# A macaron block on one core: half of a layer norm's writes moved ahead of the gates on ScalarE, and pieces of attention work shifted between recurrence steps

## The chip, the cores and the metric

The kernel runs on one core of a Trainium2 chip. The core has a matrix engine (TensorE, PE in the profile; PEld are its weight loads), a vector engine (VectorE, DVE), an activation engine (ScalarE, ACT), a general engine (GpSimd, POOL) and a queue engine that only starts transfers here (SyncE, SP). Each engine executes its own instruction stream strictly in the order in which it is written and meets the others at semaphores. PE writes to PSUM, eight banks of 128 x 512 float32. The metric is the time of one execution on the device, in microseconds (us); less is better.

## The reference

The input x has shape (8, 1024, 256). Three layers follow one another, each fed by a layer norm of x and added to x:

```python
x = x + 0.5 * ffn(layernorm(x))      # the same weights in both ffn layers
x = x + attn(layernorm(x))
x = x + 0.5 * ffn(layernorm(x))

def ffn(x):                          # a recurrence over the first axis, 8 steps, all 1024 tokens at once
    for xt in x:
        ft = sigmoid(xt @ wf.T + c @ uf.T + bf)
        it = sigmoid(xt @ wi.T + c @ ui.T + bi)
        gt = tanh(xt @ wc.T + c @ uc.T + bc)
        c = ft * c + it * gt
    return tanh(x @ wo.T + c @ uo.T + bo)

def attn(x):                         # 16 heads of width 16; k = rmsnorm(x) per head, v = -(x @ W.T)
    for t in range(1024):            # gated delta rule, q = k
        S = S * lam
        S = S + beta * outer(k[t], v[t] - k[t] @ S)
        o[t] = k[t] @ S
    return layernorm(x @ W.T + o) * w + b
```

## The kernel before, in words

The 1024 tokens are cut into 8 blocks of 128. The first ffn layer (object `ff`, tag f1) takes a block through the 8 steps t = 0 to 7 of its recurrence, and the second ffn layer (`fg`, tag f2) does the same later. A step has 24 matmul instructions of 128 x 128 in the program: 12 with the input (the list `XMM`) and 12 with the state `cst` (`CMM`), 8 of each for the two sigmoid gates and 4 for the tanh gate; the trace counts each as two, since a float32 matmul is two passes. In the second stage there is one PSUM bank for the sigmoid gates and one for the tanh gate, whatever the step, so the input matmuls of step t+1 wait in `pe_step` until ScalarE has read the sigmoid gates of step t (`fi_read`, sigmoids at L462), and those of the tanh gate until it has read that one (`g_read`, L469). VectorE makes f*c (L484), i*g (L488) and the new state (L490).

The attention layer is worked in chunks. Its preparation (keys, values, Gram matrices, a triangular inverse, and `ta` units that apply the inverse, L868) is cut into pieces with names, and the table `PERIOD` says behind which of four parts of a step each piece stands; `(2, "ta1ab")` is the first half of unit 1 of the block two before this one. All engines read the same table, each executing its own share of a piece (matmuls on PE, copies on ScalarE and VectorE). `CLOSE` does the same for the end of a block. In the table `g1` is a Gram matrix (PE L704, then ScalarE L753 and VectorE L630), `lt` and `kt` are transposes (L665, L684), `inv` is VectorE's part of the inverse (L790, L793).

The attention's state is carried through 64 hops (`HOPS`), one per ffn step, from the step numbered 49 on. In a hop PE computes with the state (`hop_states_pe`, L1058), ScalarE copies the result (`hop_act`, L1084), PE forms the update (L1075), and ScalarE and VectorE write the new state `zbd` (L1092, L1099); the next hop waits for both.

The numbered steps: 0 to 47 are the solo stage (`first_*`, blocks 0 to 5 of ff, no hops). From 48 on (`second_*`) come blocks 6 and 7 of ff with hops, steps 64 to 127 are the second ffn layer, and hops end at step 112. The preparation pieces run out at about step 84, so that from there to step 112 a step holds the recurrence and a hop alone.

What comes back from the hops is finished per block n (0 to 7), in the post work, whose first step is 57 + 8n, `u` counting from there. At u = 1 VectorE scales the output and takes statistics; at u = 2 it works out the coefficients of the layer norm `ln3`, twelve short operations in a row ending with L95, which raises the semaphore `found`. At u = 3, that is t = 4, ScalarE applies them to 8 tiles (L107), and POOL multiplies and adds (L1165, L1167). At u = 5 VectorE does statistics and coefficients for the norm in front of the second ffn layer, and at u = 6, that is t = 7, ScalarE applies these (L107 again, into `xn`). `post_act(act, i, half)` issues half 0 (tiles 0 to 3) or half 1 (tiles 4 to 7); each half first waits for `found`.

In `second_act` ScalarE's order in a step is: `hop_act`; the sigmoids; `state_act` (L1092); the tanh; `post_act` half 0; the end of the previous block if there is one; the pieces of the table; `post_act` half 1.

Of the kernel before, what the change touches and what calls it, by code (L numbers as in the profile page):

```python
# [27 lines left out]
class Link:  # L28
# [13 lines left out]
    def wait_pos(self):  # L42
        wait_pos(self.eng, self.sem, self.at)
# [87 lines left out]
class Bank:  # L131

    def __init__(self, k, ps, sem):
# [2 lines left out]

PERIOD = {0: ([], [(2, "g3abcd")], [], [(1, "ln2_late")]),
# [7 lines left out]
CLOSE = ([(2, "ta3ab")], [(2, "ta3cd")], [(1, "g2ab")], [(1, "g2cd")])  # L146
S_PIECES = (4, 5)
GRAMS = ("g0", "g1", "g2", "g3")
# [107 lines left out]
def build(nc, x, weights, cols, rows, lanes, out):  # L256
    ctx = ExitStack()
    with ctx:
# [820 lines left out]
        def hop_act(act, s):  # L1079

            j, a = divmod(s, 2)
            act.wait_ge(ks_full, s + 1)
            wait_pos(act, aligned[a], 16 * Q * j)
            act.copy(es[a], E_BANK).then_inc(e_done, 1)  # L1084
# [144 lines left out]
        def second_act(act):  # L1229
            for i in range(JOIN, END):  # L1230
                f, b, t = step_of(i)
                s = hop_at(i)
                old, done = ending(i)
                new, nxt = starting(i)
                if s is not None:
                    hop_act(act, s)
                if t == 0 and f is not None:
                    if i == SECOND:
                        act.wait_ge(ff.h_full, 4 * NB)
                    f.act_front(act, b, (2,))  # L1240
                if f is not None:
                    f.act_step(act, b, t, (0,))
                    if t == 0:
                        f.act_front(act, b, (3,))
                if s is not None:
                    state_act(act, s)
                if f is not None:
                    f.act_step(act, b, t, (1,))
                post_act(act, i, 0)
                if done is not None:  # L1250
                    for j in (2, 3) if old is ff else range(4):
                        old.act_h(act, done, j)
                for part in range(4):
                    pieces(act, *period_of(i, part), prep_act, solve_act)
                post_act(act, i, 1)
                if t == 7:
                    for part in (1, 3):
                        pieces(act, Block(i // TILE), CLOSE[part], prep_act, solve_act)
                if nxt is not None:
                    if i == SECOND - 1:  # L1260
                        act.wait_ge(ff.h_full, 4 * (NB - 1) + 2)
                    if new is fg and nxt.n == 1:
                        act.wait_ge(kg_out, 64 * NB)
                    new.act_front(act, nxt, (0, 1))
                if t == 7 and f is ff:
                    for j in (0, 1):
                        ff.act_h(act, b, j)
# [278 lines left out]
```

## Time and profile before

| | us |
|---|---|
| median of 3 executions | 1403.43 (1399.58 to 1404.81) |
| the profiled execution's own time | 1403.43 |
| its span in the trace | 1401.6 |
| PE busy | 1289.8 (92%) |
| VectorE busy | 874.8 (62%) |
| ScalarE busy | 666.5 (48%) |
| POOL busy | 268.3 (19%) |
| share of PE in the chain that ended last | 69% |

The busy figures are sums over the whole span, and matmuls are pipelined, so a busy PE isn't one at its peak. The chain that ended last is followed back from the last instruction; a share of 69% for PE beside 18% for VectorE says that most of the time the end is set by matmuls, and now and then by a wait for VectorE.

### The profile page before, as it was taken

Reading aid. Unit: us, or ns where it says so; the run is one execution under the profiler, and the core shown is the slowest. Engines: PE = TensorE matmul, PEld = TensorE weight load, DVE = VectorE, ACT = ScalarE, POOL = GpSimd, SP = SyncE. Lnnn points to the kernel's source line nnn. Section 1 sums busy time; section 2 is a strip of 40 time slices with the busy share of each in tenths; the row PEclk is TensorE's granted clock in tenths of the full one; section 3 lists DMA queues with packets and bytes.
Section 4 is the critical chain, followed back from the end, with each engine's and each line's share of the span. In section 5 each row is a group of like instructions: output and inputs, shape, how many; then the busy total and the mean of one; then the engine's idle time right before and its main releaser. Section 6 shows DMA issues by size and latency. Waiting matters only on the chain.

```text
span 1401.6 us, 58092 instructions
## 1 busy us (share of the span) xinstructions
PE 1289.8 (92%) x25763; PEld 1178.4 (84%) x25763; DVE 874.8 (62%) x2147; ACT 666.5 (48%) x1623; POOL 268.3 (19%) x350
## 2 busy tenths in 40 slices
PE   4999999999999999998899889989899999999987
PEld 4989898988989888877778777978798989898886
DVE  2656796867867667668657674765444646464632
ACT  2244444354444435553464355445365665565432
POOL 0022111131111310203501150140130504040500
PEclk9999999999999999998999899999999999999999
DMA  4010111202121123242124121522433333243000
GB/s 143 1 61 31 47 34 74 68 35 91 50 77 65 60 77 106 60 122 87 62 64 149 44 73 60 173 67 74 144 93 111 94 111 103 88 119 108 5 31 30
DMA packets 72378, 108.36 MB, mean 77 GB/s; under 512 B 12352, under 2 KB 49472, under 8 KB 70080
## 3 DMA queue, kind: packets, MB, share of 16 engines
q1 hardware_dynamic: 72128, 104.65, 23.2%
q8 instruction: 203, 3.33, 1.0%
q14 instruction: 47, 0.39, 0.1%
HBM read 53.74 MB, written 50.86 MB: 75 GB/s over the span
## 4 chain that ended last, share of the span: by engine, by line
PE 69%; DVE 18%; ACT 7%; issue 4%; DVEq 0%; ACTq 0%
PE ps L445 38%; PE ps L512 7%; PE ps L868 5%; PE ps L1058 4%; PE ps L1075 4%; PE ps L675 3%; ACT gates L462 3%; DVE prod L790 2%; PE ps L704 2%; DVE inv L793 2%; PE ps L405 2%; DVE ln_bn L83 2%; ACT zbd L1092 2%; DVE hs L526 1%; DVE ffn_rows L537 1%
## 5 line engine op out<-in xcount | busy, mean ns | idle before, releaser
L445 PE MATMUL ps<-cst,wt 128*128 128x128 f32 x2688 | 353.8, 284 | 6.8 <-DVE cst L490 6.4
L445 PEld LDWEIGHTS ps<-cst,wt 128*128 128x128 f32 x2688 | 320.6, 194 | 19.2 <-DVE cst L490 7.8
L445 PE MATMUL ps<-ffn_rows,wt 128*128 128x128 f32 x2304 | 305.2, 284 | 11.3 <-DVE hs L526 4.5
L445 PEld LDWEIGHTS ps<-ffn_rows,wt 128*128 128x128 f32 x2304 | 281.3, 197 | 22.0 <-issue 13.5
L462 ACT ACTIVATE gates<-ps,colv 128x128 f32<-128x128 f32 x448 | 127.7, 369 | 207.2 <-PE ps L445 207.1
L484 DVE TENSOR_TENSOR fc<-gates,cst 128x256 f32<-128x256 f32 x112 | 52.3, 467 | 232.5 <-ACT gates L462 232.5
L1161 POOL TENSOR_TENSOR ffn_rows<-ffn_rows,rowv 128x256 f32<-128x256 f32 x64 | 51.7, 844 | 357.2 <-DMA ffn_rows<-x_scratch 357.2
L1092 ACT ACTIVATE zbd<-ps,mask 32x256 f32<-32x256 f32 x252 | 103.8, 457 | 10.4 <-PE ps L1075 7.1
L868 PEld LDWEIGHTS ps<-inv_cols,kv 32*32 32x32 f32 x8192 | 84.3, 106 | 27.1 <-issue 12.6
L868 PE MATMUL ps<-inv_cols,kv 32*32 32x32 f32 x8192 | 99.5, 195 | 7.3 <-issue 5.8
L445 PE MATMUL ps<-kg_rows,wt 128*128 128x128 f32 x768 | 97.4, 280 | 6.5 <-DVE hs_more L526 3.5
L445 PEld LDWEIGHTS ps<-kg_rows,wt 128*128 128x128 f32 x768 | 90.3, 193 | 10.7 <-issue 6.0
L512 PE MATMUL ps<-wt,ffn_rows 128*128 128x256 f32 x384 | 93.6, 386 | 5.8 <-DVE hs L526 2.9
L83 DVE BATCH_NORM_STATS2 ln_bn<-ffn_rows 128x6 f32<-128x256 f32 x256 | 86.6, 411 | 12.5 <-ACT sc L1465 12.0
L488 DVE TENSOR_TENSOR ig<-gates 128x256 f32<-128x256 f32 x128 | 62.5, 488 | 47.0 <-ACT gates L469 43.4
L101 POOL TENSOR_SCALAR key_rows<-ffn_rows,ln_stats 128x256 f32<-128x256 f32 x64 | 39.4, 629 | 272.1 <-PE ps L839 255.6
L1084 ACT COPY e<-ps 128x512 f32<-128x512 f32 x64 | 37.4, 584 | 109.5 <-PE ps L1058 109.5
L1058 PE MATMUL ps<-zbd,xsb 128*32 128x64 f32 x4096 | 82.0, 231 | 5.3 <-issue 5.3
L1058 PEld LDWEIGHTS ps<-zbd,xsb 128*32 128x32 f32 x4096 | 72.1, 147 | 16.8 <-issue 11.6
L512 PEld LDWEIGHTS ps<-wt,ffn_rows 128*128 128x128 f32 x384 | 69.5, 190 | 17.8 <-ACT gates L462 4.2
L650 POOL TENSOR_TENSOR kg_rows<-key_rows,g_tok 128x512 f32<-128x512 f32 x32 | 46.8, 1491 | 187.3 <-DVE key_rows L604 187.3
L1099 DVE TENSOR_TENSOR zbd<-ps,mask 64x1024 f32<-64x1024 f32 x63 | 76.2, 1210 | 7.4 <-PE ps L1075 7.4
(123 smaller groups left out, 1799.1 us busy)
## 6 DMA issues: line engine op xcount, KB each, us to landing
xs_scratch<-xs_out SPq DMA_DIRECT2D x32, 512.0 KB, 3.5
xsb<-xs_scratch SPq DMA_DIRECT2D x256, 64.0 KB
ffn_rows<-x SPq DMA_DIRECT2D x32, 256.0 KB, 3.3
x_scratch<-ffn_rows SPq DMA_DIRECT2D x32, 256.0 KB, 2.8
kg_scratch<-kg_rows SPq DMA_DIRECT2D x32, 256.0 KB, 2.8
kgb<-kg_scratch SPq DMA_DIRECT2D x256, 32.0 KB, 2.3
e_scratch<-e SPq DMA_DIRECT2D x256, 32.0 KB
ffn_rows<-e_scratch SPq DMA_DIRECT2D x8, 1024.0 KB
```

The source lines that it names most:

```text
L83: link(dve.bn_stats(stats[:, b, 0:6], src[:, b, :]))
L445: mm = pe.matmul(banks[g][:, col:col + P], wt[:, w, k, m * P:(m + 1) * P], rhs, start=(x in (0, FI)), stop=(k == KT - 1 and (t == 0 or x > ...
L462: a = act.activation(gates[q][:, g, m * P:(m + 1) * P], fi[:, g * D + m * P:g * D + (m + 1) * P], ACT.Sigmoid, bias=bias[:, g, m:m + 1])
L484: a = dve.tensor_tensor(fc, gates[q][:, 0, :], cst, ALU.mult)
L488: dve.tensor_tensor(ig, gates[q][:, 1, :], gates[q][:, 2, :], ALU.mult).then_inc(self.products, 1)
L512: mm = pe.matmul(h_b[j][:, e * D:(e + 1) * D], self.xnT[b.n % len(self.xnT)][:, k, 2 * j + e, :], wt[:, WO, k, :], start=(e == 0 and k == ...
L868: mm = pe.matmul(dst.ps[32 * c:32 * c + 32, 32 * k:32 * k + 32], kv_of(n)[tok, lane, :], invT[tok, lane, :], start=True, stop=True, skip_g ...
L1058: mm = pe.matmul(E_BANK[32 * g:32 * g + 32, 64 * kk:64 * kk + 64], xs_cols[:, k // C, k % C, C * a:C * a + 2 * C], zbd[:, k, :], start=Tru ...
L1075: mm = pe.matmul(S_BANKS[out_rows, k % C, :], kgb[32 * g:32 * g + 32, a, 64 * kk:64 * kk + 64], es[a][32 * g:32 * g + 32, 64 * kk:64 * kk ...
L1092: act.activation(zbd[rows, C:2 * C, cols], S_BANKS[rows, :, cols], ACT.Copy, scale=mask4[rows, c:c + 1]).then_inc(z_done, 1)
L1099: dve.tensor_tensor(zbd[0:64, 0:C, :].rearrange("p k (c d) -> p k c d", c=SETS), S_BANKS[0:64, :, :].rearrange("p k (c d) -> p k c d", c=S ...
L1161: pool.tensor_tensor(xt[p][:, r, :], xt[p][:, r, :], rowv[:, 2, :], ALU.add).then_inc(post_done, 1)
```

## The change

Two edits. In the table `PERIOD`, `ta6cd` goes from t = 3 to the end of t = 2; `ta1ab` from the end of t = 5 to the beginning of t = 6, `ta1cd`, `ta2ab` and `ta2cd` one part later each within t = 6; and `g1abcd` is cut in two, the second half moving behind the next part of t = 7. In `second_act`, half 0 of `post_act` goes from behind the tanh to a place right behind `hop_act`, in front of the sigmoids.

```diff
 PERIOD = {...
-          2: ([(3, "ta5ab")], [(3, "ta5cd")], [(3, "ta6ab")], [(1, "lt0"), (2, "inv2")]),
-          3: ([(3, "ta6cd"), (1, "lt1"), (1, "square")], [(3, "ta7ab")], ...
+          2: ([(3, "ta5ab")], [(3, "ta5cd")], [(3, "ta6ab")], [(3, "ta6cd"), (1, "lt0"), (2, "inv2")]),
+          3: ([(1, "lt1"), (1, "square")], [(3, "ta7ab")], ...
...
-          7: ([(1, "g0ab"), (-1, "ap0")], [(1, "g0cd")], [(1, "g1abcd"), (-1, "ap1")], [(1, "km1")])}
+          7: ([(1, "g0ab"), (-1, "ap0")], [(1, "g0cd")], [(1, "g1ab"), (-1, "ap1")], [(1, "g1cd"), (1, "km1")])}
@@ second_act
                 if s is not None:
                     hop_act(act, s)
+                post_act(act, i, 0)
                 if t == 0 and f is not None:
...
                 if f is not None:
                     f.act_step(act, b, t, (1,))
-                post_act(act, i, 0)
                 if done is not None:
```

What stands on ScalarE in the last block that still has hops at its t = 4 to t = 7 (post block 6), from the copy of the hop at t = 4 on. Before (L1084 is the hop's copy, L462 the sigmoids, L1092 the state, L469 the tanh, L107 the layer norm's writes):

```order
L1084 COPY e<-ps 128x512
L462 ACTIVATE gates<-ps,colv 128x128 x4
L1092 ACTIVATE zbd<-ps,mask 32x16x16 x4
L469 ACTIVATE gates<-ps,colv 128x128 x2
L107 ACTIVATE ffn_rows<-ffn_rows,ln_stats 128x256 x8
L1084 COPY e<-ps 128x512
```

And in the changed kernel, from the same copy to the next one:

```order
L1084 COPY e<-ps 128x512
L107 ACTIVATE ffn_rows<-ffn_rows,ln_stats 128x256 x4
L462 ACTIVATE gates<-ps,colv 128x128 x4
L1092 ACTIVATE zbd<-ps,mask 32x16x16 x4
L469 ACTIVATE gates<-ps,colv 128x128 x2
L107 ACTIVATE ffn_rows<-ffn_rows,ln_stats 128x256 x4
L1084 COPY e<-ps 128x512
```

Four of the eight writes now stand in front of the sigmoids, and with them their wait for `found`. The same change stands at t = 7 of this block and at both places of all the others; where a step holds pieces of the table, these stand in front of the second four in both kernels.

The second place is PE in the solo stage, at t = 5 and t = 6, where the `ta` units (L868, 32x32) moved. Before, from the state matmuls of t = 5 on (L445 with `cst` are state matmuls, with `ffn_rows` input matmuls, L684 the transposes `kt0`):

```order
L868 MATMUL ps<-inv_cols,kv 32x32 x32
L445 MATMUL ps<-cst,wt 128x128 x6
L868 MATMUL ps<-inv_cols,kv 32x32 x32
L445 MATMUL ps<-ffn_rows,wt 128x128 x6
L684 MATMUL ps<-ident,key_rows 128x128 x8
L868 MATMUL ps<-inv_cols,kv 32x32 x32
```

And the same place now:

```order
L868 MATMUL ps<-inv_cols,kv 32x32 x32
L445 MATMUL ps<-cst,wt 128x128 x6
L445 MATMUL ps<-ffn_rows,wt 128x128 x6
L684 MATMUL ps<-ident,key_rows 128x128 x8
L868 MATMUL ps<-inv_cols,kv 32x32 x32
```

The unit that stood behind the state matmuls of t = 5 stands behind `kt0` now, so the matmuls of t = 6 follow sooner.

## Rows read from the trace of the kernel before

**Rows 1.** Windows: us, busy us (count) of PE, PEld, DVE, ACT, POOL; PEclk; DMA.
```profile
1074.00:1300.00 226.00, 220.75 (x4202) 205.50 (x4201) 129.23 (x306) 130.35 (x337) 54.64 (x74) 1.00 0.35 106
1239.01:1247.01 8.00, 8.00 (x177) 7.62 (x177) 7.59 (x19) 5.26 (x14) 6.28 (x9) 1.00 0.33 90
```
**Rows 2.** Timeline, post block 6, t = 4: start us, us, engine, line, operation, [idle before].
```profile
1240.17 2.05 PE L445 MATMUL ps<-cst,wt 128*128 128x128 f32 x16
1240.30 0.59 ACT L1084 COPY e<-ps 128x512 f32<-128x512 f32 x1 [2.55 <-PE ps L1058]
...
1242.26 1.14 ACT L462 ACTIVATE gates<-ps,colv 128x128 f32<-128x128 f32 x4 [1.38 <-PE ps L445]
...
1243.24 1.16 PE L445 MATMUL ps<-cst,wt 128*128 128x128 f32 x8
...
1244.24 2.84 PE L445 MATMUL ps<-kg_rows,wt 128*128 128x128 f32 x24
...
1245.12 0.62 ACT L469 ACTIVATE gates<-ps,colv 128x128 f32<-128x128 f32 x2
1245.29 0.17 DVE L95 SCALAR_TENSOR_TENSOR ln_stats<-ln_bn,ln_stats 128x8 f32<-128x8 f32 x1
...
1245.64 4.04 ACT L107 ACTIVATE ffn_rows<-ffn_rows,ln_stats 128x256 f32<-128x256 f32 x8
```
**Rows 3.** Timeline, t = 4 of post block 4, then of post block 7.
```profile
1095.63 1.14 ACT L462 ACTIVATE gates<-ps,colv 128x128 f32<-128x128 f32 x4 [1.38 <-PE ps L445]
...
1098.30 0.65 DVE L95 SCALAR_TENSOR_TENSOR ln_stats<-ln_bn,ln_stats 128x8 f32<-128x8 f32 x1
...
1307.27 1.14 ACT L462 ACTIVATE gates<-ps,colv 128x128 f32<-128x128 f32 x4 [5.26 <-PE ps L445]
...
1307.93 0.17 DVE L95 SCALAR_TENSOR_TENSOR ln_stats<-ln_bn,ln_stats 128x8 f32<-128x8 f32 x1
```
**Rows 4.** Timeline, t = 7 of post blocks 3, 6 (L512 alone) and 7.
```profile
1045.09 1.14 ACT L462 ACTIVATE gates<-ps,colv 128x128 f32<-128x128 f32 x4 [1.37 <-PE ps L445]
...
1047.05 0.17 DVE L95 SCALAR_TENSOR_TENSOR ln_stats<-ln_bn,ln_stats 128x8 f32<-128x8 f32 x1
...
1268.48 3.62 PE L512 MATMUL ps<-wt,kg_rows 128*128 128x256 f32 x16
...
1325.15 1.14 ACT L462 ACTIVATE gates<-ps,colv 128x128 f32<-128x128 f32 x4 [4.31 <-PE ps L445]
...
1328.07 0.17 DVE L95 SCALAR_TENSOR_TENSOR ln_stats<-ln_bn,ln_stats 128x8 f32<-128x8 f32 x1
```
**Rows 5.** Windows: a gap of PE, then three stretches at the low clock.
```profile
684.35:687.54 3.19, 0.00 (x0) 0.00 (x1) 2.96 (x8) 3.07 (x6) 1.17 (x2) 1.00 0.00 0
688.90:692.30 3.40, 3.40 (x47) 3.23 (x39) 3.27 (x3) 0.58 (x1) 3.32 (x3) 0.50 0.13 31
654.80:668.40 13.60, 11.25 (x162) 10.11 (x163) 9.42 (x35) 3.25 (x4) 0.00 (x0) 0.50 0.03 8
914.20:921.00 6.80, 4.22 (x74) 3.85 (x75) 6.36 (x27) 0.82 (x2) 0.54 (x1) 0.50 0.05 13
```
**Rows 6.** Timeline: the first state matmuls of a step, in a stretch at the low clock.
```profile
819.67 3.17 PE L445 MATMUL ps<-cst,wt 128*128 128x128 f32 x16
```
**Rows 7.** Timeline, t = 4 of post block 0: VectorE beside POOL, and the gap of PE.
```profile
681.82 0.85 DVE L61 TENSOR_TENSOR hs<-rms 128x128 f32<-128x128 f32 x1
...
684.24 0.29 DVE L61 TENSOR_TENSOR hs<-rms 128x128 f32<-128x128 f32 x1
...
687.54 0.71 PE L851 MATMUL ps<-ident,inv 128*128 128x128 f32 x4 [3.19 <-DVE inv_cols L801]
```
**Rows 8.** Timeline, t = 7: in the solo stage, then in step 71.
```profile
394.90 1.99 PE L512 MATMUL ps<-wt,ffn_rows 128*128 128x256 f32 x8 [0.42 <-ACT gates L462]
...
857.18 1.13 PE L512 MATMUL ps<-wt,ffn_rows 128*128 128x256 f32 x4
...
858.73 1.59 PE L868 MATMUL ps<-inv_cols,kv 32*32 32x32 f32 x128 [0.42 <-DVE key_rows L630]
```

6 rows, old and new, of the table PERIOD are left out of this document.

## The prediction

> **What bounds the kernel now.** I read the totals first: PE is busy nearly all the time, the other engines far less. Then windows, to see where PE has slack. From 1074 to 1300 us, where a step holds only the recurrence and a hop, PE is busy 220.75 of 226 us, and one whole step of 8.00 us is 8.00 us of PE [rows 1]. So in that stage anything that makes PE wait goes to the end of the kernel in full. Then the timeline of one step there, to see how close ScalarE and VectorE run to PE. The reader is to see in [rows 2] that the sigmoids start at 1242.26, as soon as PE has filled their bank, that they end at 1243.40, and that PE starts the next step's 24 input matmuls at 1244.24. Those wait for exactly these sigmoids, since the bank is theirs. Allowing 0.1 us between engines, the sigmoids may come 0.75 us later before PE stands. The last thing read is when the coefficients are ready: L95 ends at 1245.46.
>
> **The moved half of the layer norm.** Behind the hop's copy, which ends at 1240.89, ScalarE idles 1.38 us until the sigmoids [rows 2]; eight writes take 4.04, so four take 2.07 with their start. If the coefficients were there, the writes would fill the idle time and delay the sigmoids by about 0.7, just inside the slack. They are not: ScalarE waits in order for `found`, and queued behind that wait are the sigmoids, the state writes for the next hop and the tanh; for these wait PE's next input matmuls, the next hop and VectorE's new state.
>
> Block 6, t = 4: ready at 1245.46, plus 2.10 for starting and four writes, gives sigmoids at 1247.56 instead of 1242.26, 5.30 later. Less the slack of 0.75 this is a stall of 4.55. Then 16 of the 24 input matmuls run (1.9 us of 2.84), but the last 8 need the tanh, which ends 2.34 behind the sigmoids' end (1245.74 against 1243.40): 0.35 more. The old order made the following copy late and cost the next step 0.25, which comes back. Together 4.65. Block 4 has L95 ending at 1098.95 against sigmoids at 1095.63 [rows 3]: 5.42 later, by the same working 4.8. Block 5 lies between or a little under, 4.5 taken. Block 7 has no hop any more: L95 ends at 1308.10, sigmoids at 1307.27 [rows 3], hence 2.93 later, and since PE takes up its input matmuls right behind the sigmoids there, no slack: 2.9. Sum at t = 4: 4.8 + 4.5 + 4.65 + 2.9 = 16.9.
>
> Block 3, t = 7: L95 ends at 1047.22, sigmoids at 1045.09 [rows 4], so 1047.22 + 2.10 - 1045.09 = 4.23 later, 3.5 beyond the slack. Here PE's next work is the output matmuls, 16 in 3.62 [rows 4]; the second half of them needs the tanh, 2.34 behind the sigmoids, where the first half covers 1.8: 0.45 more with the hand-over. 3.9 each, and blocks 3 to 6 repeat this to 0.05 us, four of them: 15.6. Block 7: 1328.24 + 2.10 - 1325.15 = 5.19, no slack; 0.3 comes back, since PE's transposes no longer wait for the writes: 4.9. Sum at t = 7: 20.5.
>
> Blocks 0 to 2 reach both places while VectorE is ahead, because PE is slowed by the preparation; there the coefficients are ready and I count no stall. Stalls together: 37.4.
>
> **The clock.** PE would stand 2.9 to 4.9 us nine times (four at t = 4, five at t = 7). In the trace all eight gaps of PE between 2.3 and 5.9 us after its start-up were followed by a stretch at a granted 0.50, the 1.2 GHz level; the gap of 3.19 by 3.40 us of it [rows 5]. Matmul work in these stretches was 2.8 to 11.25 us, 5.8 in the mean of the eight; three are shown. A group of 16 state matmuls took 3.17 there against 2.05 [rows 6, 2], so 0.35 of such work is lost, 2.0 per stall. I take the mean: 9 x 2.0 = 18. Ends: nothing, if PE is dense enough around each stall that the clock stays up, and 9 x 3.9 = 35 with 11.25 us each.
>
> The Trainium skill ("TensorE: Matmul & The Clock Gate", HAM oscillation) says that a TensorE left waiting falls back to the half clock and reckons the penalty as half of the throttled time. By that the term would be 9 x 5.8 x 0.5 = 26 and the sum 8 more; the measured group says 0.35, and that is kept.
>
> **What the moved half brings.** In blocks 0 and 1 POOL's multiply-adds start some 4 us sooner. Beside POOL VectorE's short operations took 0.85, alone 0.29 [rows 7]; five to six of them stood in that overlap, ahead of the work for which PE waited 3.19. I take 1.7 us less for each of the two gaps, and 3.40 x 0.35 = 1.2 each because the low stretch behind them then falls away: -5.8. Ends: 0, if POOL's earlier work hits the gates' products instead, and -9 with the gaps gone altogether.
>
> The Trainium skill ("SBUF — State Buffer", on the port pair shared by VectorE and GpSimd) calls the pair an exclusive lock held for a whole instruction. By that the overlap only changes place and the gain could be nothing, which is the upper end just named.
>
> **The table.** PE has the same matmuls in another order, so a moved unit costs only where a wait opens or closes. In the solo stage ScalarE's copies of `g1` stood ahead of the sigmoids of t = 7 and held PE 0.42 [rows 8]; now they stand behind: -0.42 in five blocks, -2.1. In steps 55, 63 and 71 the second half of `g1` moves behind the last output matmuls, which had covered the copies with 1.13 us, and the unit behind it, which waited 0.42 already, needs the same bank [rows 8]: +1.1 three times, +3.3. The shifts between t = 2 and 3 and t = 5 and 6 count nothing: PE stays busy in the solo stage, and in the joint stage the wait at t = 3 is for VectorE, which no moved matmul hurries. If that cover failed, a unit of 64 small matmuls (half of 1.59) would be exposed in some eight blocks, 6 us either way.
>
> **The sum.** 1403.4 (the profiled execution's own time, which is also the median of the three) + 37.4 + 18 - 5.8 - 2.1 + 3.3 = 1454.2, say 1454.
>
> **Rivals.**
> *Stalls without the clock.* The same waits, but the clock never falls: 1436. For it: PE is denser in this stage than where the eight gaps lay. Against: those eight had no exception.
> *Stalls with long low stretches.* Each costs what the longest did: 1454 - 18 + 35 = 1471. For it: a slow PE makes VectorE and ScalarE late in turn. Against: the long ones lay where VectorE was full.
> *Coefficients are ready in time*, the other side. If VectorE ended L95 before the hop's copy ends, all blocks would behave as blocks 0 and 1: no stall, the late copies gone (0.75), the gain of 5.8: 1403.4 - 5.8 - 0.75 + 1.2 = 1398. It decides at L95 before 1240.89; the row says 1245.46, and VectorE's chain starts only with the state of t = 3, which the change does not move. Its twelve steps have POOL beside them, and without that the chain would still end beyond the copy.
> *The wait is hidden*, time unchanged at 1404: it needs PE slack of 4 us per step, and there is none in [rows 1].
>
> **Chances.** Forecast (stalls with short low stretches) 0.55, stalls alone 0.20, long stretches 0.13, ready in time 0.07, hidden 0.05. The range takes in stalls alone and long stretches with some play for block-to-block luck: 1425 to 1478. A measurement of this kernel tells about 0.5% from no change, so faster has 0.07, same 0.05, slower 0.88.
>
> **What would show it.** In the changed kernel's timeline, t = 4 and 7 of blocks 3 to 7: L107 x4 between L1084 and L462, with an idle time ended by L95 ahead of it, 3 to 4 us long; PE idle 3 to 5 us until L462, released by ScalarE; nine low stretches behind 1040 us. Step 108, now 8.00, would be near 12.7. The gap of 3.19 at block 0 would shrink. The solo stage would be shorter by about 2 us, steps 55, 63 and 71 longer by 1. It is wrong if ScalarE's wait for L95 is short, or if PE is seen working through it.

## The result, and the profile after

The changed kernel takes 1448.78 us (median of 3 executions, 1444.20 to 1451.89) against 1403.43: a ratio of 1.0325, 95% interval 1.0271 to 1.0381. Slower by 45 to 46 us (45.4 by the medians, 45.6 by the ratio); the forecast was 1454, with 1425 to 1478 as its range.

The profiled execution of the changed kernel took 1437.1 us, 11.7 less than the median; comparisons by trace use this one, and where a comparison goes by medians the text says so. First the page of the changed kernel, busy time by engine and the chain that ended last:

```profile
PE 1298.4 (90%) x25763; PEld 1182.9 (82%) x25763; DVE 877.4 (61%) x2147; ACT 666.4 (46%) x1623; POOL 273.0 (19%) x350
...
PE 63%; DVE 20%; ACT 10%; issue 5%; DVEq 0%; ACTq 0%
```

The counts of instructions are those of before, and the busy times nearly so. In the chain PE fell from 69% to 63%, VectorE and ScalarE rose: the end hangs more often on a wait for one of them.

To see where the time went I compared when the same step's sigmoids start in both traces. Steps 0 to 49: 2.6 us later. Step 49 to step 86 (the joint stage with the preparation): 12.1 us shorter. Step 86 to step 127, which I call the late stretch from here on: 345.6 us before, 388.8 after, 43.2 longer. Windows of the changed kernel: the late stretch, then a gap of PE with what follows it, four times (columns as in [rows 1]).

```profile
1027.51:1416.31 388.80, 343.94 (x5438) 318.23 (x5439) 182.43 (x459) 185.53 (x488) 71.81 (x96) 0.96 0.24 72
...
1203.57:1206.72 3.15, 0.00 (x2) 0.00 (x1) 0.02 (x1) 3.12 (x9) 0.00 (x0) 1.00 0.33 104
1206.80:1210.20 3.40, 3.05 (x13) 2.39 (x14) 2.30 (x4) 3.35 (x9) 0.00 (x0) 1.00 0.03 10
1256.58:1260.79 4.21, 0.00 (x0) 0.00 (x1) 0.96 (x5) 3.11 (x9) 2.72 (x5) 0.89 0.20 53
1260.10:1266.90 6.80, 6.11 (x56) 5.89 (x60) 3.66 (x4) 4.86 (x13) 6.49 (x9) 0.51 0.15 45
...
1354.24:1358.89 4.65, 0.01 (x1) 0.00 (x0) 1.26 (x9) 3.13 (x9) 0.00 (x0) 1.00 0.01 2
1359.10:1362.50 3.40, 3.40 (x9) 2.75 (x10) 1.05 (x3) 2.21 (x5) 0.00 (x0) 0.53 0.02 5
```

In each of the three gaps shown PE does nothing and ScalarE is busy for 3.1 us: four writes of L107, then four sigmoids. There are nine gaps that end with the late sigmoids, at t = 4 of post blocks 4 to 7 (3.36, 2.37, 4.21, 3.15) and at t = 7 of blocks 3 to 7 (3.16, 3.15, 3.15, 3.18, 4.65), 30.4 us in all. Seven were followed by a stretch at the 1.2 GHz level, six of 3.4 us and one of 6.8, 27.3 us together; those at 1176.40 and 1203.57 were not (the third row shows 1.00). Before, the late stretch had no gap of PE over 1.41 us and no time at the lower level.

The whole mechanism stands in one step, t = 4 of post block 6, the place of [rows 2]:

```profile
1251.44 5.55 POOL L1161 TENSOR_TENSOR ffn_rows<-ffn_rows,rowv 128x256 f32<-128x256 f32 x8 [60.56 <-DMA ffn_rows<-x_scratch]
...
1252.48 0.58 ACT L1084 COPY e<-ps 128x512 f32<-128x512 f32 x1 [2.55 <-PE ps L1058]
...
1255.42 1.16 PE L445 MATMUL ps<-cst,wt 128*128 128x128 f32 x8
...
1256.37 0.65 DVE L61 TENSOR_TENSOR ln_stats<-ln_stats 128x8 f32<-128x8 f32 x1
1257.05 0.17 DVE L63 SCALAR_TENSOR_TENSOR ln_stats<-ln_stats 128x8 f32<-128x8 f32 x1
...
1257.45 0.17 DVE L95 SCALAR_TENSOR_TENSOR ln_stats<-ln_bn,ln_stats 128x8 f32<-128x8 f32 x1
1257.65 2.07 ACT L107 ACTIVATE ffn_rows<-ffn_rows,ln_stats 128x256 f32<-128x256 f32 x4 [4.59 <-DVE ln_stats L95]
...
1259.63 1.10 ACT L462 ACTIVATE gates<-ps,colv 128x128 f32<-128x128 f32 x4
...
1260.79 3.57 PE L445 MATMUL ps<-kg_rows,wt 128*128 128x128 f32 x15 [4.21 <-ACT gates L462]
```

ScalarE ends the hop's copy at 1253.06 and stands 4.59 us until L95. PE ended its state matmuls at 1256.58, the sigmoids' operands had long been ready, and PE stands 4.21 us until sigmoids that wait behind L107. From the sigmoids of the step before to those of this one it is 13.19 us, where it was 8.00. From the start of this hop to the next, as in [rows 1], it is 15.02 us instead of 8.00, since the work behind the gap ran in part at the lower level:

```profile
1251.19:1266.21 15.02, 10.81 (x177) 10.13 (x177) 9.68 (x20) 7.89 (x19) 13.04 (x19) 0.79 0.23 64
```

The table of waits (us in total, times, longest) of the changed kernel:

```profile
ACT ffn_rows L107 <- DVE ln_stats L95: 43.8, 10, 6.7
...
PE ps L512 <- ACT gates L462: 18.0, 7, 4.6
PE ps L445 <- ACT gates L462: 17.0, 15, 4.2
...
PE ps L851 <- DVE inv_cols L801: 5.1, 4, 1.4
PE ps L665 <- DVE zbd L1099: 4.7, 2, 3.7
```

The first was 7.3 before; 38.0 of the 43.8 lie at the nine late places. The next two, 3.2 and 4.2 before, are what it does to PE. The last two were 8.7 and 8.6 before: in the joint stage PE waits less for VectorE. They have different causes, which the traces of the experiments tell apart (below).

### The profile page after: what moved, and what is told of

The parts are those of the page before. It is cut to its first block, busy times and chain, and to the rows that moved or that the text cites. A ratio compares the mean times of both kernels' runs of the same rounds, so it can differ in the third digit from the quotient of the medians.

```text
span 1435.3 us, 58092 instructions
## 1 busy us (share of the span) xinstructions
PE 1298.4 (90%) x25763; PEld 1182.9 (82%) x25763; DVE 877.4 (61%) x2147; ACT 666.4 (46%) x1623; POOL 273.0 (19%) x350
## 4 chain that ended last, share of the span: by engine, by line
PE 63%; DVE 20%; ACT 10%; issue 5%; DVEq 0%; ACTq 0%
PE ps L445 33%; PE ps L512 8%; PE ps L868 6%; PE ps L1058 4%; ACT gates L462 3%; ACT zbd L1092 3%; PE ps L675 3%; DVE ln_bn L83 2%; PE ps L1075 2%; PE ps L704 2%; DVE prod L790 2%; DVE inv L793 2%; ACT ffn_rows L107 2%; PE ps L405 2%; DVE hs L526 1%
## 5 line engine op out<-in xcount | busy, mean ns | idle before, releaser
L445 PE MATMUL ps<-cst,wt 128*128 128x128 f32 x2688 | 355.0, 284 | 8.1 <-DVE cst L490 6.4
L445 PEld LDWEIGHTS ps<-cst,wt 128*128 128x128 f32 x2688 | 321.8, 195 | 20.2 <-DVE cst L490 7.4
L445 PE MATMUL ps<-ffn_rows,wt 128*128 128x128 f32 x2304 | 303.2, 283 | 16.8 <-ACT gates L462 7.3
L445 PEld LDWEIGHTS ps<-ffn_rows,wt 128*128 128x128 f32 x2304 | 279.8, 196 | 28.0 <-issue 13.5
L462 ACT ACTIVATE gates<-ps,colv 128x128 f32<-128x128 f32 x448 | 127.2, 366 | 208.8 <-PE ps L445 208.8
L484 DVE TENSOR_TENSOR fc<-gates,cst 128x256 f32<-128x256 f32 x112 | 56.3, 503 | 266.1 <-ACT gates L462 265.8
L1161 POOL TENSOR_TENSOR ffn_rows<-ffn_rows,rowv 128x256 f32<-128x256 f32 x64 | 52.2, 850 | 393.8 <-DMA ffn_rows<-x_scratch 393.8
L445 PE MATMUL ps<-kg_rows,wt 128*128 128x128 f32 x768 | 101.1, 287 | 14.1 <-ACT gates L462 9.7
L868 PE MATMUL ps<-inv_cols,kv 32*32 32x32 f32 x8192 | 100.2, 195 | 12.4 <-issue 7.6
L868 PEld LDWEIGHTS ps<-inv_cols,kv 32*32 32x32 f32 x8192 | 84.7, 106 | 32.4 <-issue 12.9
L512 PE MATMUL ps<-wt,ffn_rows 128*128 128x256 f32 x384 | 97.4, 397 | 14.5 <-ACT gates L462 11.3
L445 PEld LDWEIGHTS ps<-kg_rows,wt 128*128 128x128 f32 x768 | 93.8, 199 | 18.5 <-ACT gates L462 10.6
L1092 ACT ACTIVATE zbd<-ps,mask 32x256 f32<-32x256 f32 x252 | 103.8, 457 | 8.7 <-PE ps L1075 5.7
L512 PEld LDWEIGHTS ps<-wt,ffn_rows 128*128 128x128 f32 x384 | 71.8, 196 | 28.3 <-ACT gates L462 13.0
L107 ACT ACTIVATE ffn_rows<-ffn_rows,ln_stats 128x256 f32<-128x256 f32 x136 | 70.3, 592 | 43.8 <-DVE ln_stats L95 43.8
L650 POOL TENSOR_TENSOR kg_rows<-key_rows,g_tok 128x512 f32<-128x512 f32 x32 | 50.5, 1605 | 187.9 <-DVE key_rows L604 187.9
L1058 PEld LDWEIGHTS ps<-zbd,xsb 128*32 128x32 f32 x4096 | 72.6, 148 | 15.1 <-issue 9.9
L1084 ACT COPY e<-ps 128x512 f32<-128x512 f32 x64 | 37.4, 585 | 98.7 <-PE ps L1058 98.7
```

What stands on the lines that cost most here:

```text
L107: act.activation(dst[:, b, :], src[:, b, :], ACT.Identity, bias=self.nm[:, b:b + 1], scale=self.rs[:, b:b + 1]).then_inc(self.applied, 1)
L445: mm = pe.matmul(banks[g][:, col:col + P], wt[:, w, k, m * P:(m + 1) * P], rhs, start=(x in (0, FI)), stop=(k == KT - 1 and (t == 0 or x > ...
L462: a = act.activation(gates[q][:, g, m * P:(m + 1) * P], fi[:, g * D + m * P:g * D + (m + 1) * P], ACT.Sigmoid, bias=bias[:, g, m:m + 1])
L484: a = dve.tensor_tensor(fc, gates[q][:, 0, :], cst, ALU.mult)
L512: mm = pe.matmul(h_b[j][:, e * D:(e + 1) * D], self.xnT[b.n % len(self.xnT)][:, k, 2 * j + e, :], wt[:, WO, k, :], start=(e == 0 and k == ...
L650: pool.tensor_tensor(kg_rows.rearrange("p (b h d) -> p b h d", h=H, d=HD)[:, 2 * r:2 * r + 2, :, :], key_rows.rearrange("p (b h d) -> p b ...
```

## The experiments

Theory A, from the forecast: where the coefficients come late, half 0 ahead of the sigmoids makes ScalarE wait in order for L95, PE stalls for the sigmoids, and short falls of the clock follow. Rivals: the table is the loss; the writes are, not the wait; the clock falls are most of it, or none. Each kernel below was timed over several rounds beside the kernel before on the same chip, whose median there was 1402.1 to 1403.6, so I use ratios.

| kernel | median us | ratio, 95% interval | late stretch us | low clock in it us |
|---|---|---|---|---|
| before | 1403.4 | 1 | 345.6 | 0 |
| changed | 1448.8 | 1.0325 (1.0271 to 1.0381) | 388.8 | 27.3 |
| move alone | 1450.3 | 1.0327 (1.0286 to 1.0369) | 397.3 | 47.8 |
| table alone | 1404.0 | 0.9990 (0.9956 to 1.0025) | 345.7 | 0 |
| early where ready, new table | 1399.6 | 0.9974 (0.9945 to 1.0002) | 345.6 | 0 |
| early where ready, old table | 1396.0 | 0.9952 (0.9926 to 0.9978) | 345.6 | 0 |
| early at t = 4 only | 1419.2 | 1.0113 (1.0073 to 1.0153) | 359.6 | 10.2 |
| early at t = 7 only | 1430.3 | 1.0187 (1.0151 to 1.0223) | 372.0 | 20.5 |
| changed, stalls filled | 1433.0 | 1.0224 (1.0190 to 1.0257) | 380.3 | 0 |
| early where ready, g1 split in the solo stage | 1397.2 | 0.9950 (0.9921 to 0.9979) | 345.5 | 0 |
| early at t = 4 of blocks 0, 1 | 1398.2 | 0.9965 (0.9926 to 1.0004) | 345.5 | 0 |
| writes without the wait | 1400.4 | 0.9983 (0.9951 to 1.0015) | 345.4 | 0 |
| joint stage filled | 1399.3 | 0.9974 (0.9941 to 1.0007) | 343.9 | 0 |
| t = 4 only, POOL later | 1400.2 | 0.9982 (0.9957 to 1.0008) | 351.1 | 3.4 |

### One edit at a time

The move alone: `PERIOD` as before, `post_act(act, i, 0)` behind `hop_act`.

> Half 0 of the layer norm's writes moved ahead of the sigmoids, the table left as before. Theory A (the loss is ScalarE's in-order wait for the coefficients at t = 4 and t = 7 of blocks 3 to 7, with short clock falls behind it): the nine PE gaps of 2.4 to 4.7 us stay, the stretch from step 86 to the end is 40 to 45 us longer than before, total 1440 to 1452. Rival B (the loss comes from the table, its split Gram piece and shifted ta units): near 1405. On the gain of about 12 us that the changed kernel shows in the joint stage (508 to 1040 us): if the moved half brings it (POOL earlier), this kernel has it too and is at or below the changed kernel; if the table brings it, this kernel lacks it and stands at 1455 to 1462.

Measured 1.0327: the whole loss, and the nine gaps (33.0 us). The late stretch is 51.7 us longer than before, beyond the 40 to 45 expected: the gaps are 2.6 us longer in all than in the changed kernel's trace, and all nine were followed by low stretches, 47.8 us of them instead of 27.3. Its joint stage (step 49 to 86) was 7.0 us shorter than before without the new table.

The table alone: the new `PERIOD`, `post_act` half 0 behind the tanh.

> The table alone, the layer norm's half 0 behind the tanh as before. Theory A: no PE gap that ends with the sigmoids at t = 4 and t = 7, PE waits 1.5 instead of 0.42 us before L868 in steps 55, 63 and 71, solo gaps of 0.42 gone, total 1400 to 1407 (+1.2 by the sum). If the joint stage's gain comes from the table: 1388 to 1394. Rival B (the table is the loss): 1430 to 1450.

0.9990, no change that can be told. The late stretch is as before to 0.1 us. The table is not the loss, and no gain of it can be told either.

### Half 0 early only where the coefficients are ready

```diff
+        def early(i):
+            b, u = post_of(i)
+            return b is not None and ((u == 3 and b.n <= 3) or (u == 6 and b.n <= 1))
...
-                post_act(act, i, 0)
+                if early(i):
+                    post_act(act, i, 0)
...
                     f.act_step(act, b, t, (1,))
+                if not early(i):
+                    post_act(act, i, 0)
```

> Both edits, but half 0 goes ahead of the sigmoids only where the trace of before shows the coefficients ready: at t = 4 of post blocks 0 to 3 and at t = 7 of post blocks 0 and 1; elsewhere it stays behind the tanh. Theory A: all nine late gaps and their low stretches go, the time from step 86 on is as before, total 1388 to 1403. Rival (the loss lies in POOL or VectorE being disturbed by earlier multiply-adds, not in ScalarE's wait): over 1415.

> The same rule for half 0 with the table as before. If the joint gain is the moved half's (POOL's multiply-adds start earlier in blocks 0 to 2): 1388 to 1400 and within 3 us of the same rule with the new table. If it is the table's: 1401 to 1405, and the same rule with the new table 8 to 12 us below it. If it is only how often the granted clock falls in an execution: both near 1403, and the low stretches between 508 and 1040 us differ from run to run of one kernel.

0.9974 and 0.9952. Both late stretches are 345.6 us, that of before. So the late places are the loss, all of it, and what the moved half does in blocks 0 to 3 is a gain: 6.7 us (3.1 to 10.4) in this kernel with the old table. That is one of the highest values among the kernels that have it and no stall: they lie between 0.9950 and 0.9983, 2 to 7 us. The new table lies 0.0022 above the old one, 3.1 us, but the two intervals overlap. In the kernel with the old table, late stretch:

```profile
1026.95:1372.55 345.60, 330.47 (x5438) 307.53 (x5439) 182.94 (x459) 184.87 (x489) 72.08 (x96) 1.00 0.27 81
```

The same 5438 matmuls as in the changed kernel take 330.47 us of PE instead of 343.94, and PE idles 15.1 us instead of 44.9.

### t = 4 and t = 7 apart

`early(i)` is `u == 3` in the one and `u == 6` in the other, for all blocks, with the new table.

> The changed kernel with half 0 ahead of the sigmoids at t = 4 only; at t = 7 it is behind the tanh in every block. Theory A (each stall costs on its own): the four gaps at t = 4 of blocks 4 to 7 stay, the five at t = 7 go, and the gain at t = 4 of blocks 0 to 2 stays: 1403.6 - 5.8 + 1.2 + 16.9 + 4 x 2.0 = 1424, 1418 to 1430. Rival (one late place makes the next one late too, so that the stalls don't add up): the sum of this loss and that of the kernel with t = 7 alone is more than 5 us away from the whole kernel's 46.

> The same with half 0 early at t = 7 only. Theory A: the five gaps at t = 7 of blocks 3 to 7 stay, the four at t = 4 go: 1403.6 + 1.2 + 20.5 + 5 x 2.0 = 1435, 1428 to 1440; the gain in the joint stage is absent if it comes from t = 4 (POOL's multiply-adds earlier), and low stretches behind 1040 us are five at most.

1.0113 (15.9 us, 20 expected) and 1.0187 (26.2 us, 31 expected). By the medians they are 42.1 together, beside 45 to 46 for the whole kernel, so the stalls add up within the 5 us that the rival was given. In the late stretch it is 14.1 and 26.4, together 40.5 beside 43.2, but the first of these traces lacks one of the four stalls, as follows, so this sum says less. One reason why t = 4 cost less than expected is in block 6 of its trace, the same step as above:

```profile
1244.37 0.59 ACT L1084 COPY e<-ps 128x512 f32<-128x512 f32 x1 [2.54 <-PE ps L1058]
...
1245.56 0.17 DVE L95 SCALAR_TENSOR_TENSOR ln_stats<-ln_bn,ln_stats 128x8 f32<-128x8 f32 x1
1245.76 2.08 ACT L107 ACTIVATE ffn_rows<-ffn_rows,ln_stats 128x256 f32<-128x256 f32 x4 [0.81 <-DVE ln_stats L95]
1246.31 3.65 POOL L1165 TENSOR_TENSOR ffn_rows<-ffn_rows,rowv 128x256 f32<-128x256 f32 x5 [61.38 <-DMA ffn_rows<-x_scratch]
```

POOL's additions (L1161 in the kernel before; four lines were added above it here) wait for a transfer. Here it landed after L95: nothing ran beside the coefficients, each took 0.17, and ScalarE waited 0.81 instead of 4.59 us, PE 0.43 instead of 4.21. A stall at t = 4 of blocks 4 to 6 depends on where that landing falls. At t = 7, and at t = 4 of block 7, all twelve coefficient operations took 0.17 us in the traces of before and of the changed kernel: there the coefficients come late without POOL.

### The clock by itself

The changed kernel, and in the nine stalled steps, between PE's last state matmuls and the work that waits for the sigmoids:

```diff
+        def hold_clock(pe, i):
+            b, u = post_of(i)
+            if b is None or not ((u == 3 and b.n >= 4) or (u == 6 and b.n >= 3)):
+                return
+            pe.wait_ge(bank[7].read, 1 + max(o for k, o in FILL.values() if k == 7))
+            for r in range(10):
+                pe.matmul(ps[7][:, :P], wt[:, 0, 0, :P], ident, start=True, stop=True,
+                          skip_group_check=True)
```

> The changed kernel, and in the nine steps where PE waits for the late sigmoids (t = 4 of blocks 4 to 7, t = 7 of blocks 3 to 7) PE does ten more 128 x 128 matmuls with constants into bank 7, which nothing uses any more: about 2.4 us of work ahead of a wait of 3.2 to 4.7 us, so the wait's end isn't moved. Theory A with a clock term (9 x 2.0 forecast, 8 to 19 from the low stretches of 27 and 48 us seen behind 1030 us in two executions): the low stretches there go and the time falls by 8 to 19 from the changed kernel's 1449, to 1430 to 1441. Rival (the low stretches lie where PE's speed sets nothing): 1447 to 1451 although they go. Second rival (a gap of a microsecond is enough for the clock to fall, or it falls for another reason): low stretches stay, 1447 to 1451.

1.0224 against 1.0325 and 1.0327: 14 us back by the medians (give or take 7 to 9). Its late stretch, then block 6, t = 4:

```profile
1028.75:1409.03 380.28, 352.83 (x5618) 328.25 (x5619) 185.69 (x459) 185.83 (x488) 72.63 (x96) 1.00 0.24 74
...
1255.66 2.40 PE L1199 MATMUL ps<-ident,wt 128*128 128x128 f32 x20
...
1256.51 2.07 ACT L107 ACTIVATE ffn_rows<-ffn_rows,ln_stats 128x256 f32<-128x256 f32 x4 [4.20 <-DVE ln_stats L95]
...
1259.66 2.05 PE L445 MATMUL ps<-kg_rows,wt 128*128 128x128 f32 x16 [1.60 <-ACT gates L462]
```

### The wait, or the writes

The rule with the old table, and at the nine late places four writes of constants, which wait for nothing, ahead of the sigmoids:

```diff
+                for r in range(4):
+                    act.activation(inv[:, D * r:D * r + D], rowv[:, 1, :], ACT.Identity,
+                                   bias=colv[:, 0, 0:1], scale=1.0).then_inc(spared, 1)
```

> The wait apart from the writes. Half 0 as in the rule with the old table (early only where ready), and in the nine late places ScalarE does, ahead of the sigmoids, four more writes of 128 x 256 from constants that wait for nothing; half 0 itself follows behind the tanh. Theory A (the wait for L95 is what costs; four writes fit into ScalarE's 1.38 us of idle time and the 0.75 us that the sigmoids may come later): no PE gap over 1 us at these places and 1394 to 1402, at most 0.3 x 9 = 3 us over the rule alone. Rival (the 2.1 us of writes ahead of the sigmoids cost by themselves): 9 x 1.3 to 2.1, that is 1408 to 1415.

```profile
1233.86 0.59 ACT L1084 COPY e<-ps 128x512 f32<-128x512 f32 x1 [2.52 <-PE ps L1058]
1234.34 1.70 ACT L1166 ACTIVATE inv<-rowv,colv 128x256 f32<-128x256 f32 x4
1235.95 1.13 ACT L462 ACTIVATE gates<-ps,colv 128x128 f32<-128x128 f32 x4
...
1236.80 1.16 PE L445 MATMUL ps<-cst,wt 128*128 128x128 f32 x8
...
1237.79 2.84 PE L445 MATMUL ps<-kg_rows,wt 128*128 128x128 f32 x24
```

0.9983, and the late stretch 345.4, not longer at all. The writes fit ahead of the sigmoids, and PE goes on without a gap. (They take 1.70 against L107's 2.07, so the slack of the forecast isn't used up to its end.) It is the wait. By the medians this kernel lies 4 us above the rule alone, but the late stretch where the writes were added shows none of it.

### What makes the coefficients late

With half 0 early at t = 4 only, POOL's additions are moved behind the coefficients:

```diff
-            if u == 2:
+            if u == 3:
+                pool.wait_ge(ln3.found, LN_OPS * (n + 1))
                 pool.wait_ge(x1_in[p], b.landed)
```

> The kernel with half 0 early at t = 4 only (1.0113 of before), and POOL's eight additions of post step u = 2 (L1161, 5.5 us) moved to u = 3, where they wait until the coefficients are found. In the trace nine of the twelve coefficient operations take 0.65 us beside those additions and 0.17 where POOL is idle, so L95 should end about 4 us sooner in blocks 4 to 6: at t = 4 ScalarE's wait for L95 is 0.3 to 1.0 us instead of 3.3 to 4.7, PE's gap under 1 us instead of 2.4 to 4.3, and no low stretch follows. 11 to 14 us of stalls and 3 to 6 of clock go: 1399 to 1407. My forecast said that without POOL the chain would still end beyond the hop's copy: that should hold, by under 1 us. Rivals: the additions, now beside the gates' products and POOL's multiply-adds, make VectorE's state late in the same step and give the gain back (1412 to 1420); or the operations stay at 0.65 because something else slows them.

```profile
1236.10 0.59 ACT L1084 COPY e<-ps 128x512 f32<-128x512 f32 x1 [2.52 <-PE ps L1058]
...
1236.90 0.17 DVE L63 SCALAR_TENSOR_TENSOR ln_stats<-ln_stats 128x8 f32<-128x8 f32 x1
...
1237.51 2.07 ACT L107 ACTIVATE ffn_rows<-ffn_rows,ln_stats 128x256 f32<-128x256 f32 x4 [0.82 <-DVE ln_stats L95]
1239.48 1.11 ACT L462 ACTIVATE gates<-ps,colv 128x128 f32<-128x128 f32 x4
...
1240.65 2.05 PE L445 MATMUL ps<-kg_rows,wt 128*128 128x128 f32 x16 [0.45 <-ACT gates L462]
```

0.9982 against 1.0113. All twelve coefficient operations take 0.17 us now. (It was seven or eight of them, not nine, that took some 0.65 beside POOL in blocks 4 to 6 of before.) In blocks 4 to 6 the wait for L95 is 0.79, 0.80 and 0.82 us, and each costs 1.0 us now; block 7, where PE still stands 2.01 us and a low stretch of 3.4 follows, makes up the rest of the 5.6 us by which the late stretch is longer. So at t = 4 of blocks 4 to 6 the loss is made by two things together: in-order waiting, and POOL beside VectorE; in block 7 it is the waiting alone. A rest of 0.8 us stays, as the forecast said: the chain ends beyond the copy even with nothing beside it.

### Where the gain in the joint stage is

> The kernel before with one thing changed: half 0 goes ahead of the sigmoids at t = 4 of post blocks 0 and 1 alone. My forecast put the whole gain of the moved half there (5.8 us, from PE's waits for the inverse behind VectorE beside POOL). If so this kernel is where the rule for blocks 0 to 3 with the old table is (ratio 0.995, 1396): 1394 to 1400, and PE's gaps before L851 at t = 4 of blocks 0 and 1 are 1.4 instead of 3.2 us. If the gain is in blocks 2 and 3 or at t = 7: 1401 to 1405.

The rule is `u == 3 and b.n <= 1` with the old table. 0.9965: it cannot be told from 0.9952, so blocks 0 and 1 at t = 4 may carry all of the gain; the interval reaches no change, so that isn't proved. What the trace shows is the wait in question, 3.19 before [rows 7]:

```profile
684.75 0.72 PE L851 MATMUL ps<-ident,inv 128*128 128x128 f32 x4 [1.39 <-DVE inv_cols L801]
```

This wait goes with half 0 at t = 4 in every trace: 3.2 us in the three kernels without it early there (before, table alone, t = 7 only), 1.4 in the ten others (the kernel with the joint stage filled, whose extra matmuls stand in front of it, left out). The other wait of the joint stage that shrank, that of lt0 (L665) in step 58, goes with the table, whose ta6cd now stands in front of it: 5.7 to 6.0 us in the five kernels with the old table, 2.8 to 4.6 in the nine with the new. The forecast had this shift at nothing, and the time of the table alone shows nothing of it.

The low time of all executions (the estimate from the mean clock, above) tells what the gain is made of. The five kernels that have half 0 early in the ready blocks and nothing else that costs (the rule with either table, with g1 split, with blocks 0 and 1 alone, and with the writes; 58 executions) are 4.6 us shorter than before in the mean and have 6.6 us less at the lower level, worth 2.8 us at 0.42 (the 6.6 is known to some 3 us). So roughly half of the gain would be low stretches that don't come any more.

> The rule that puts half 0 ahead of the sigmoids only where the coefficients are ready, the table's shifted ta units, and the second half of g1 moved only in the solo stage; in the joint stage g1 is whole as before. If the 3.6 us between the same rule with the new and with the old table (1399.6 and 1396.0) are the uncovered g1 copies in steps 55, 63 and 71 (forecast 3 x 1.1): this kernel is at 1396 or 2.1 below, 1393 to 1397. If they come from the shifted ta units or from chance: 1397 to 1401.

```diff
+SECOND_T7 = ([(1, "g0ab"), (-1, "ap0")], [(1, "g0cd")], [(1, "g1abcd"), (-1, "ap1")], [(1, "km1")])
...
-            return Block(b), PERIOD[t][part]
+            return Block(b), (SECOND_T7 if t == 7 else PERIOD[t])[part]
```

0.9950. The three waits of 1.53 before L868 are gone from its trace, but its time is that of the rule with the old table, not 2.1 below: 2 to 3 us can't be told in this kernel.

### Holding the clock up elsewhere

```diff
+KEEP = {(58, 3): 10, (60, 2): 4, (66, 3): 4, (68, 2): 4, (75, 2): 6, (76, 2): 5}
...
+                    for r in range(KEEP.get((i, part), 0)):
+                        pe.matmul(ps[3][:, :P], wt[:, 0, 0, :P], ident, start=True, stop=True,
+                          skip_group_check=True)
```

> The rule for half 0 with the table's split of g1 in the solo stage only (ratio 0.995 by itself), and PE does extra 128 x 128 matmuls with constants into bank 3, free between a hop's copy and the next hop, ahead of its six longest waits of the joint stage: 10 before the lt0 of step 58, 4 before that of step 66, 6 before al of step 75, 4, 4 and 5 before tt0 of steps 60, 68 and 76. If low stretches there follow these waits and cost 0.35 to 0.4 of their length (31 to 44 us of them in the executions of the rule's kernels): up to 10 us faster, 1386 to 1395. Rival (VectorE sets the pace of the joint stage, so a faster PE only waits longer, or the filler delays what it stands before): 1396 to 1403.

0.9974: no gain over the rule without the extra matmuls (0.9950), if not a loss (the intervals overlap). In its trace PE still stands 3.50 us before lt0 of step 58 and 3.14 before al of step 75, behind the extra matmuls, and the low stretches of the joint stage are not gone: 41.0 us of them, against 23.9 in the trace of the rule without the matmuls. But this is one trace against one. Over the twelve executions of each, by the estimate from the mean clock, this kernel has 53 us at the lower level and the same one without the extra matmuls 63, and its mean time is 2 us longer, where 10 us less should bring 4. So the filler may have held the clock up for some of the time, and if so something else took the gain back, as the rival had it: PE waits for VectorE anyway, or the filler delays what it stands before. Which of the two, and what a joint stage at the full clock would be worth, stays open.

## Why the prediction was right, and where not

**The late coefficients: right.** The ordering of the events was as said: L107 x4 between L1084 and L462, idle until L95, nine gaps at the nine named places. The forecast's 37.4 us for them is 34.7 with the clock held up. By place: t = 4 was put at 4.8, 4.5, 4.65 and 2.9; from one step's sigmoids to the next it took 4.3, 3.4, 5.2 and 2.8 more in the changed kernel's trace. Step 108, from hop to hop, was to be near 12.7, or 14.7 with the 2.0 of clock, and took 15.02. The miss of 1.1 in block 5 has a cause the forecast didn't name: the landing of x1, which decides how many of the coefficient operations have POOL beside them, seven in block 5 of before and four in that of the changed kernel.

**The clock: right in kind, its size too large and too sure.** From eight gaps of before, all followed by a low stretch, the forecast took nine times the mean. In the changed kernel's trace seven of nine were, mostly by 3.4 us; in that of the move alone all nine, by 5.3 us in the mean. So the term of 18 was 8.5 in the one, 17.0 in the other, and 14 by the medians. The step that was mis-sized is "I take the mean: 9 x 2.0 = 18." The eight low stretches behind that mean were 6.8 us long each in the mean, six of them in the joint stage where VectorE was full; the nine here had 3.0 and 5.3 per gap, and for one execution it is a draw. The rival with no clock fall (1436) is what the filled kernel shows, at 1433.

The Trainium skill ("TensorE: Matmul & The Clock Gate", HAM oscillation) puts the penalty at half of the throttled time. PE's busy time agrees with it in the changed kernel's trace: 343.94 - 330.49 = 13.5 us more for the same 5438 matmuls, 0.49 of 27.3. With the move alone it is 19.9 us for 47.8, 0.42. The path lengthened by 0.31 to 0.39, since part of the slowed work stood where PE would have waited anyway: PE's idle time grew by 29.8 us in the changed kernel, while the filled one's waits made 34.7.

**The gain of the moved half: right in its two parts, as far as they can be told.** 5.8 forecast, 6.7 measured (3.1 to 10.4) with the old table, 4.6 in the mean of the five kernels that have it and no stall. PE's two waits were to shrink by 1.7 each and did by 1.8, from 3.19 and 3.17 to 1.41 and 1.40, and no low stretch follows them in the changed kernel's trace. The 12.1 us that the changed kernel's own trace shows in the joint stage are more than that; this execution had 27.3 us of low stretches there where the one before had 54.6 (before 1040 us, by the granted clock). The ten other kernels with half 0 early at t = 4 of blocks 0 and 1 took 505 to 523 us for that stage, with 17 to 48 us of low stretches. One trace of before and one of after can't price a term of 6 us there.

**The table: right at two places, one missed, and its sum can't be told.** Steps 55, 63 and 71 have their wait before L868 at 1.53 instead of 0.42 [rows 8], as forecast, and the solo waits of 0.42 at t = 7 are gone. The last of the three, and the gap at block 0, in the changed kernel:

```profile
688.36 0.72 PE L851 MATMUL ps<-ident,inv 128*128 128x128 f32 x4 [1.41 <-DVE inv_cols L801]
...
848.89 1.29 PE L868 MATMUL ps<-inv_cols,kv 32*32 32x32 f32 x128 [1.53 <-DVE key_rows L630]
```

The solo stage was to be 2 us shorter; the trace has it 2.6 longer. But the kernel with the move alone, whose solo stage has the very code of before, was 3.2 longer too. That claim wasn't decidable from a trace, and I had made it. The shift between t = 2 and 3 was put at nothing; it shortened PE's wait before lt0, as shown above, without a gain that can be told.

**The sum.** Waits 34.7, clock 14 and moved half -4.6 to -6.7 give 42 to 44; measured were 45 to 46. The table has three comparisons, none of them significant: +3.1 (0.9974 against 0.9952), -0.3 (1.0325 against 1.0327) and -1.4 (alone). So the sum closes to within 5 us, no better. The forecast had 37.4, 18, -5.8 and +1.2, that is 51: the waits some 3 us and the clock some 4 us too large.

## What to carry to other kernels

An instruction may go ahead of others on an in-order engine only where what it waits for is there: read the time of the releaser and the time of the new place, block by block, since the same loop has blocks on either side; here the move by rule gains 0.2 to 0.5% and the move everywhere loses 3.3%. The cost of a wait is the idle time of the engine that sets the end, less its slack, plus the clock; the clock part can be measured by itself, by work without effect put in front of the stall. And before a gain of a few us is read out of two traces, compare a stage whose code is the same in both: here such stages differed by 3 us, and where the clock falls often by much more. If every execution's mean granted clock is on record, compare times at equal clock: here it gave the size of the clock term, which single traces had left between 8.5 and 17 us.

## What the hardware showed

A short VectorE operation beside a row of POOL operations took 0.65 us in place of 0.17 and came once every 0.68; POOL's eight additions took 5.55, 0.69 each. VectorE got one operation in for each of POOL's: eight operations with 8 columns lost 0.48 us each, 3.8 us together. Operations with 128 columns in [rows 7] took 0.85 instead of 0.29 beside POOL. The Trainium skill ("SBUF — State Buffer", two separate sides) calls the port pair shared by the two engines an exclusive lock, held for a whole instruction. By that the price of overlap is the number of short operations times the other engine's duration; the trace agrees (0.68 against 0.69). I had used the page only for a gain that might be nothing. Used for the chain itself, it asks for POOL's additions to be moved, and the kernel with half 0 early at t = 4 went from 1.0113 to 0.9982 by it. What that move brings to the kernel before, without the moved half, was not run.

Gaps of PE of 3.15 and 2.37 us were not followed by a low stretch, others of 3.15 were, and in the kernel with POOL later one of 2.01 us was. In the kernel with g1 split in the solo stage even one of 3.74 us (before lt0 of step 58) was not. A length of gap by itself doesn't say whether the clock falls.
